# Splitting the first mixture's experts into two fp16 parts, and moving pieces of the dense loop, in a four-block network on one core

## The chip, the core and the metric

One core of a Trainium2 chip runs the whole network in one launch. The metric is the device time of one execution in microseconds (us). TensorE (PE in the rows) has two clock levels here, 1.2 and 2.4 GHz; the profile gives the granted clock as a share of the higher one (0.50 or 1.00, or a mean of both over a stretch).

## The reference, cut to what matters

Four residual blocks follow each other: a recurrent attention, a mixture of experts, a second recurrent attention with an MLP, and a second mixture. The change is in the second block and in the loop of the fourth:

```python
# block 2: N = 4096 tokens of C = 128, E = 8 experts, K = 2, at most CAP = 512 rows each, H = 512
disp = zeros((E, CAP, C)).at[ids_f, pos_c].add(xr * keep[:, None])        # scatter of tokens to experts
h    = relu(einsum('enc,ech->enh', disp, ew1) + eb1[:, None, :])
eo   = einsum('enh,ehc->enc', h, ew2) + eb2[:, None, :]
y    = eo[ids_f, pos_c] * (probs_f * keep)[:, None]                       # back to the tokens
# block 4: E = 16 experts, every token through all of them ("dense"), weighted by a top-4 softmax
for e in range(16): acc += (gelu(x @ w1[e] + b1[e]) @ w2[e] + b2[e]) * c[:, e]
```

## The kernel before

Every engine has its own program, written out by hand; engines wait for each other by semaphores that count steps (`S("name")`, `at(n)` is "step n is done", `at(n, k)` is "step n-k is done"). Each engine takes its instructions strictly in the order written. Tokens are handled in eight batches `b` of 512 (four tiles of 128).

**Routing and scatter (stage 5).** While PE, ACT and DVE work out the logits and places of a batch, POOL issues eight indirect DMAs for each batch (`scatter`, L563) that write rows into `disp` in DRAM. All engines end the stage together: `stage_end` drains an engine, adds to `stage_done`, and waits for the others. SP waits for the landing of all scatters and loads `disp` back as `xd` with four DMAs, two experts each (L439).

**First mixture (stage 6).** PE computes the spread bias `eb2` (L1499 with `spread`), transposes the rows of experts 0 and 1 (L1506), and then, for each expert `e`: `hidden0(e+1)` (four fp32 matmuls 128x512, one for each quarter `h` of the hidden units), `transpose_rows(e+2)`, `outputs0(e)` (four token tiles `t`, four fp32 matmuls 128x128 each). A tile of outputs alternates between two PSUM banks, so tile `t` waits for `eo` of two tiles before. ACT copies the transposed rows (L781) and applies the bias and relu (L788), in the order `hidden0(e)`, `xdT_copy(e+2)`. DVE adds the bias to each output tile (L1225). POOL scatters each tile of outputs to `y_rows` with an indirect DMA (L580). SP then fetches `y_rows` (L448).

**Second attention (stage 7 on).** DVE adds the fetched rows to the residual (`combine`, L1236) and takes the token statistics; ACT takes square roots (`deviations`, L803 and L804), DVE the reciprocals (`make_z`), ACT then scales (`make_h`, L811), PE transposes. On ACT, `deviations(0)` and `deviations(1)` both stand ahead of `make_h(0)`.

**Dense loop.** For each batch and each of 16 experts, PE does `hidden1(e+3)` (six fp16 matmuls 128x512: weights and tokens are already split in high and low parts) and `outputs1(e)` (24 fp16 matmuls 128x128); ACT applies the gelu (L972) and makes the high part (L976), POOL the low part (L638), DVE accumulates (L1452). The MLP and the routing of the next batch are cut in pieces that stand after certain values of `e`, by `if e == ...` on each engine: `hidden11`, `outputs11`, `transpose12`, `logits12` on PE; `gelu11` (L929) and others on ACT; `add_mlp`, `inverse_deviation`, `normalise12` (L1351) and others on DVE.

Of the kernel before, what the change touches and what calls it, by code (L numbers as in the profile page):

```python
# [18 lines left out]
def build(nc, I, out):  # L19
# [22 lines left out]
    with ctx:  # L42
# [79 lines left out]
        def at(n, k=0):  # L122
# [6 lines left out]
                    "rows5", "lg5_T", "xdT", "m0_hid",  "m1_cT", "m1_hid", "m1_high",  # L129
                    "xn7",  "kq_high", "v_copied7", "gk_copied", "sg_7", "gate_ln", "gate_high",  # L130
                    "o1_sq", "sg_silu",   "hid11", "w_high", "lg_exp", "z_std",
# [4 lines left out]
                    "gate_low", "yg1_ready", "z_added",   "mlp_added", "xn12", "x_low", "lg12_added", "lg_less", "z_stats"],  # L136
# [22 lines left out]
        s_eb2_mm, s_eb2 = sem("eb2_spread"), sem("eb2_copied")  # L159
        s_zeroed, s_eo = sem("rows_cleared"), sem("outputs_scattered")  # L160
        s_scattered = [sem(n) for n in ("first_tokens_scattered", "tokens_scattered")]
# [44 lines left out]
        rows5 = [A23[:, 2 * NT * RW * u:2 * NT * RW * (u + 1)].rearrange("p (k n c) -> p k n c", k=TOP0, c=RW)  # L206
                 for u in range(RING5)]
        rows5_int = [A23[:, 2 * NT * RW * u:2 * NT * RW * (u + 1)].bitcast(i32).rearrange("p (k n c) -> p k n c", k=TOP0, c=RW)
# [136 lines left out]
        xdT = halves(0)  # L345
# [9 lines left out]
        def _(sp):  # L355
# [79 lines left out]
            sp.wait_ge(s_scattered[0], 16 * TOP0 * NT)  # L435
            sp.wait_ge(s_scattered[1], 16 * TOP0 * NT * (B - 1))
# [26 lines left out]
        def _(pool):  # L463
# [83 lines left out]
            def write_ids(b):  # L547
                if b >= RING5:
                    pool.wait_ge(s_scattered[b % RING5], 16 * TOP0 * NT)
                elif b == RING5 // 2:  # L550
                    for k in range(B // 2):
                        pool.wait_ge(s_back[k], BACK[k])
                pool.tensor_copy(rows5_int[b % RING5][:, :, :, ID], out_ids[:, :, bts(b, NT)]).then_inc(S("ids5"), 1)

            def scatter(b):
# [4 lines left out]
                for t in range(NT):  # L560
                    for k in range(TOP0):
                        g = b * NT + t
                        pool.indirect_dma_start(out=disp[:, :], in_=rows5[b % RING5][:, k, t, :], in_offset=None,  # L563
                                                out_offset=bass.IndirectOffsetOnAxis(ap=slot_to[:, k, g:g + 1], axis=0),
                                                bounds_check=ROWS - 1, oob_is_err=False).then_inc(s_scattered[min(b, 1)], 16)
# [79 lines left out]
        def _(act):  # L645
# [88 lines left out]
            def xT5_copy(b):  # L734
# [4 lines left out]
                r = rows5[b % RING5]  # L739
# [21 lines left out]
            for b in range(B):  # L761
# [17 lines left out]
            def xdT_copy(e):  # L779
                act.wait_ge(S("trd"), at(e))  # L780
                A_(xdT[e % 2], bank(e % 2), ACT.Copy).then_inc(S("xdT"), 1)  # L781
# [9 lines left out]
            xdT_copy(0)  # L791
            xdT_copy(1)
# [173 lines left out]
            def all_experts(b, last_batch):  # L966
                for e in range(E1):
# [9 lines left out]
                    if not last_batch:  # L977
                        if e == 3:
                            hT11_copy(b + 1)
                        if e == 5:  # L980
# [3 lines left out]
                        if e == 12:  # L984
                            x_copies(b + 1)
                        if e == 14:
# [10 lines left out]
        def _(dve):  # L997
# [153 lines left out]
            def normalise5(b):  # L1151
# [3 lines left out]
                for t in range(NT):  # L1155
                    g = b * NT + t
                    last = TS(rows5[b % RING5][:, 0, t, 0:C], resid[:, g, :], x_mv[:, g, 0:1], x_rstd[:, g:g + 1], SUB, MUL)
# [52 lines left out]
            stage_end(dve, 5)  # L1210
# [4 lines left out]
            V.tensor_copy(eb2_rep, bank(6, 2).rearrange("p k (e c) -> p (k e) c", c=C)).then_inc(s_eb2, 1)  # L1215
# [6 lines left out]
            dve.wait_ge(s_eb2, 1)  # L1222
            for n in range(E0 * NT):
# [715 lines left out]
```

## Time and profile before

| | us |
|---|---|
| median of three runs (lowest to highest) | 1030.35 (1029.15 to 1031.43) |
| the profiled execution's own time | 1029.19 |
| its span in the trace | 1027.5 |
| stage 5's last scatter issued, to the first mixture's start on PE | 352.5 to 357.8 |
| first mixture on PE | 357.8 to 423.7 |
| last of its output scatters issued by POOL | 427.5 |
| dense loop's eight batches | about 617 to 1024 |

Times are from the start of the span. Busy time over the whole span: PE 837.6 us (82%), DVE 619.5 (60%), ACT 609.7 (59%), POOL 596.6 (58%). The share is a mean over stages that have different limits, so each part of the change is read in its own stage.

### The profile page before, as it was taken

How to read it: one execution, taken by the hardware profiler on the slowest of the kernel's cores; microseconds unless marked ns; L12 is line 12 of the kernel's file. 1: busy time of each engine (PE TensorE's matmuls, PEld its weight loads, DVE VectorE, ACT ScalarE, POOL GpSimd, SP SyncE). 2: the span in 40 equal slices, each digit the busy share in tenths (PEclk: the TensorE clock that was granted, in tenths of full speed). 3: DMA queues.
4: the chain of work that ended last, by engine and by line, in shares of the span. 5: the costliest groups of instructions: out<-in, count | busy, mean ns of one | idle time of the engine just before them, and what ended most of it. 6: DMA issues, size and time to landing. Idle time of an engine off the chain costs nothing.

```text
span 1027.5 us, 17302 instructions
## 1 busy us (share of the span) xinstructions
PE 837.6 (82%) x5766; PEld 499.9 (49%) x5766; DVE 619.5 (60%) x1916; ACT 609.7 (59%) x908; POOL 596.6 (58%) x382
## 2 busy tenths in 40 slices
PE   1988467558998199468589679999999999999998
PEld 1335112115443067422233255767676767676776
DVE  4419999973665111196588475756565656565564
ACT  1654233313444033169747448888888888888885
POOL 4004999720566524400487766676767676767685
PEclk9989798996999589879899788999999999999999
DMA  4699200008000210245000000000000000000000
GB/s 129 99 120 198 88 0 0 16 13 217 28 16 7 55 38 22 64 121 164 0 1 1 0 1 1 2 11 0 11 0 10 0 10 1 10 0 10 0 12 12
DMA packets 50130, 38.28 MB, mean 37 GB/s; under 512 B 5483, under 2 KB 42078, under 8 KB 50078
## 3 DMA queue, kind: packets, MB, share of 16 engines
q1 hardware_dynamic: 47006, 35.17, 15.4%
q0 software_dynamic: 3072, 2.51, 0.9%
q8 instruction: 21, 0.34, 0.2%
q14 instruction: 31, 0.25, 0.1%
HBM read 18.05 MB, written 14.88 MB: 32 GB/s over the span
## 4 chain that ended last, share of the span: by engine, by line
PE 50%; DVE 10%; issue 6%; POOL 5%; ACT 4%; POOLq 3%; DMA 1%; SPq 0%; DVEq 0%; ACTq 0%
PE PS L1499 48%; POOLq L178 3%; DVE resid L1452 2%; PE PS L1506 2%; POOL scratch L591 1%; POOL disp L563 1%; ACT scratch L811 1%; DVE scratch L1289 1%; DVE scratch L1351 1%; POOL scratch L596 1%; POOL A L616 1%; DVE stats L1328 1%; POOL scratch L638 1%; ACT scratch L929 0%; DVE resid L1236 0%
## 5 line engine op out<-in xcount | busy, mean ns | idle before, releaser
L638 POOL TENSOR_TENSOR scratch<-scratch 128x1024 f16<-128x1024 f32 x128 | 272.7, 2133 | 120.5 <-ACT scratch L976 118.6
L1452 DVE SCALAR_TENSOR_TENSOR resid<-PS,coef,resid 128x128 f32<-128x128 f32 x512 | 144.1, 344 | 156.3 <-PE PS L1499 155.1
L1499 PEld LDWEIGHTS PS<-A,scratch 128*128 128x128 f16 (+1 forms) x3328 | 211.1, 105 | 30.4 <-POOL scratch L638 0.7
L1499 PE MATMUL PS<-A,scratch 128*128 128x128 f16 (+1 forms) x3328 | 222.0, 224 | 0.0
L1499 PE MATMUL PS<-A 128*128 (+1 forms) x768 | 188.6, 383 | 0.0
L972 ACT ACTIVATE scratch<-PS,cols 128x512 f32<-128x512 f32 x256 | 163.6, 683 | 31.7 <-PE PS L1499 19.1
L1499 PE MATMUL PS<-scratch,ident 128*128 128x512 f32 x176 | 97.0, 675 | 64.6 <-DVE scratch L1103 53.7
L976 ACT ACTIVATE scratch<-scratch 128x1024 f16<-128x1024 f32 x128 | 135.3, 1057 | 6.0 <-ACT scratch L972 1.6
L526 POOL TENSOR_TENSOR scratch<-A 128x1024 f32<-128x1024 f32 x32 | 76.6, 2403 | 88.9 <-DVE A L1079 75.7
L1499 PEld LDWEIGHTS PS<-A 128*128 128x128 f16 x768 | 72.3, 99 | 72.3 <-issue 9.1
L1499 PEld LDWEIGHTS PS<-scratch,ident 128*128 128x128 f32 x176 | 32.0, 204 | 123.7 <-DVE scratch L1103 83.2
L563 POOL DMA_INDIRECT disp<-A,scratch x64 | 62.7, 980 | 48.8 <-DVE scratch L1191 31.1
L591 POOL TENSOR_TENSOR scratch<-scratch,A 128x1024 f32<-128x1024 f32 x16 | 37.7, 2357 | 83.2 <-ACT scratch L875 70.7
L1094 DVE TENSOR_TENSOR_SCAN PS<-PS,scratch 128x512 f32<-128x512 f32 x64 | 74.9, 1217 | 2.9 <-POOL scratch L526 0.9
L1506 PE MATMUL PS<-ident,scratch 128*128 128x128 f32 x128 | 22.2, 302 | 55.7 <-ACT scratch L811 25.3
L1499 PE MATMUL PS<-scratch,w_r 128*8 128x512 f32 (+1 forms) x128 | 62.1, 621 | 5.9 <-ACT scratch L747 5.0
L580 POOL DMA_INDIRECT y_rows<-A x32 | 31.1, 971 | 44.9 <-DVE A L1225 39.4
L1499 PE MATMUL PS<-A,pickg 128*128 128x512 f16 x192 | 47.6, 400 | 10.0 <-ACT scratch L875 3.6
L717 ACT ACTIVATE PS<-A 128x512 f32<-128x512 f32 x40 | 24.0, 601 | 49.1 <-DVE PS L1094 48.6
L1506 PEld LDWEIGHTS PS<-ident,scratch 128*128 128x128 f32 x128 | 15.5, 153 | 67.5 <-issue 54.1
L1289 DVE TENSOR_TENSOR_SCAN scratch<-PS,scratch 128x512 f32<-128x512 f32 x32 | 37.4, 1208 | 12.4 <-PE PS L1499 11.9
L1225 DVE TENSOR_TENSOR A<-PS,A 128x128 f32<-128x128 f32 x32 | 9.3, 292 | 50.8 <-PE PS L1499 50.8
(272 smaller groups left out, 1261.0 us busy)
## 6 DMA issues: line engine op xcount, KB each, us to landing
A<-A SPq DMA_DIRECT2D x22, 256.0 KB, 5.6
y_rows<-zeros SPq DMA_DIRECT2D x8, 512.0 KB, 6.0
A<-y_rows SPq DMA_DIRECT2D x16, 256.0 KB, 3.6
disp<-zeros SPq DMA_DIRECT2D x4, 528.0 KB, 20.6
A<-disp SPq DMA_DIRECT2D x4, 528.0 KB, 6.0
resid<-in_L_attn_x SPq DMA_DIRECT2D x8, 256.0 KB, 4.8
A<-scratch SPq DMA_DIRECT2D x8, 256.0 KB, 4.5
A<-in_L_ffn_ew SPq DMA_DIRECT2D x1, 2048.0 KB, 12.4
```

The source lines that it names most:

```text
L526: pool.tensor_tensor(c_ring[n % 3], bkR[:, 2 * p:2 * p + 2, :], vR[:, i, :].unsqueeze(1).to_broadcast([128, 2, T]), MUL).then_inc(S("r0_c" ...
L563: pool.indirect_dma_start(out=disp[:, :], in_=rows5[b % RING5][:, k, t, :], in_offset=None, out_offset=bass.IndirectOffsetOnAxis(ap=slot_t ...
L580: pool.indirect_dma_start(out=y_rows[:, :], in_=eo[:, ex * NT + t, :], in_offset=None, out_offset=bass.IndirectOffsetOnAxis(ap=xd[:, ex * ...
L591: pool.tensor_tensor(cbuf[n % 2], cs[n % 2], v1[:, bts(b, T)].unsqueeze(1).to_broadcast([128, 2, T]), MUL).then_inc(S("r_c"), 1)
L638: pool.tensor_tensor(h_low[n % 4], h_full[n % 2], h_high[n % 4], SUB).then_inc(S("m1_low"), 1)
L972: A_(h_full[e % 2][:, h * T:(h + 1) * T], bank((e * HC1 + h) % 4), ACT.Gelu, scale=1.0 / SCALE, bias=cols[:, MB1 + e * HC1 + h:MB1 + e * H ...
L976: A_(h_high[e % 4], h_full[e % 2], ACT.Copy).then_inc(S("m1_high"), 1)
L1094: V.tensor_tensor_scan(out=bank(2 + 2 * (n % 2) + u), data0=bank(u), data1=c_ring[n % 3][:, u, :], initial=0.0, op0=MUL, op1=ADD).then_inc ...
L1289: last = V.tensor_tensor_scan(out=state[:, j, :], data0=bank(2 + j), data1=cbuf[n % 2][:, j, :], initial=0.0, op0=MUL, op1=ADD)
L1452: last = STT(out=resid[:, g, :], in0=bank(4 + e % 2)[:, t * C:(t + 1) * C], scalar=coef[:, t, e:e + 1], in1=resid[:, g, :], op0=MUL, op1=ADD)
L1499: return nc.tensor.matmul(o, l, r, start=start, stop=stop)
L1506: last = nc.tensor.transpose(tile(dst, t), src[:, t, :], ident[:, :])
```

## The change

Four things. **(1)** Both weights of the first mixture are split into a high fp16 part (ACT, scaled) and the rest as a low fp16 part (DVE), six of eight pieces at the end of stage 5 and two inside stage 6; the ring of scatter rows moves within its buffer to leave room. The rows and the hidden values are split too, and each fp32 matmul becomes three fp16 ones (high x high, high x low, low x high). **(2)** The bias `eb2` is spread and copied at the end of stage 5, the coefficients too, and POOL adds to `stage_done` without a drain. **(3)** A square root on ACT behind stage 6 loads its table early; the DVE scalars of `make_z` become `scalars7`, which for batch 0 stands ahead of `combine(1)`. **(4)** In the dense loop most pieces of the next batch stand one expert later.

```diff
@@ POOL
             def write_ids(b):
                 if b >= RING5:
-                    pool.wait_ge(s_scattered[b % RING5], 16 * TOP0 * NT)
+                    pool.wait_ge(s_scattered[0], 16 * TOP0 * NT * 4)
...
-                if b == RING5 - 4:
+                if b == 4:
                     write_ids(B - 1)
-            stage_end(pool, 5)
+            pool.sem_inc(stage_done, 1)
@@ ACT
-            stage_end(act, 5)
-
+            def weights0_high(k):
+                hl, w = ((e0_hl1, e0w1), (e0_hl2, e0w2.rearrange("p e i c -> p e (i c)")))[k // 4]
+                two = slice(2 * (k % 4), 2 * (k % 4) + 2)
+                A_(hl[:, two, 0, :], w[:, two, :], ACT.Copy, scale=SCALE).then_inc(S("e0_high"), 1)
...
+            act.wait_ge(s_scattered[1], 16 * TOP0 * NT * (B - 5))
+            for k in range(6):
+                weights0_high(k)
+            stage_end(act, 5)
...
+                    act.wait_ge(S("m0_low"), at(n, 4))
                     act.wait_ge(S("m0_hid_mm"), at(n))
-                    A_(hid[e % 2][:, h, :], bank(2 + h), ACT.Relu,
+                    A_(hid_full[n % 4], bank(2 + h), ACT.Relu, scale=1.0 / SCALE,
                        bias=cols[:, EB1 + n:EB1 + n + 1]).then_inc(S("m0_hid"), 1)
+                    if h < 2:
+                        act.wait_ge(S("m0_hid"), at(n))
+                        A_(hid_hl[e % 2][:, 0, h, :], hid_full[n % 4], ACT.Copy).then_inc(S("m0_high"), 1)
...
             for e in range(E0):
                 hidden0(e)
                 if e < E0 - 2:
-                    xdT_copy(e + 2)
+                    xd_high(e + 2)
+                if e == 0:
+                    act.wait_ge(s_scattered[2], 16 * TOP0 * NT)
+                    weights0_high(6)
+                if e == 1:
+                    weights0_high(7)
             stage_end(act, 6)
+            A_(nm7[:, 0:1], epsc[:, 0:1], ACT.Sqrt)
@@ DVE
+            def xd_low(e):
+                dve.wait_ge(S("xd_high"), at(e))
+                TT(xd_hl[e % 2][:, 1, :], bank(e % 2), xd_hl[e % 2][:, 0, :], SUB).then_inc(S("xdT"), 1)
+
+            def hidden0_low(e, h):
...
+                if h < 2:
+                    dve.wait_ge(S("m0_high"), at(2 * e + h))
+                else:
+                    dve.wait_ge(S("m0_hid"), at(n))
+                    st.done(V.tensor_copy(high, hid_full[n % 4]))
+                TT(low, hid_full[n % 4], high, SUB).then_inc(S("m0_low"), 1)
...
+            for e in range(E0):
+                if e < E0 - 1:
+                    hidden0_low(e + 1, 0)
+                    hidden0_low(e + 1, 1)
+                if e < E0 - 2:
+                    xd_low(e + 2)
+                outputs0(e * NT)
+                if e < E0 - 1:
+                    hidden0_low(e + 1, 2)
+                outputs0(e * NT + 1)
+                if e < E0 - 1:
+                    hidden0_low(e + 1, 3)
+                outputs0(e * NT + 2)
+                outputs0(e * NT + 3)
+                if e in (1, 2):
+                    weights0_low(5 + e)
...
             combine(0)
+            scalars7(0)
             combine(1)
             make_z(0)
+            scalars7(1)
@@ PE
                     pe.wait_ge(S("m0_hid"), at(e * HC0 + h, HC0))
-                    mm(bank(2 + h), e0w1[:, e, h * 128:(h + 1) * 128], xdT[e % 2]).then_inc(S("m0_hid_mm"), 1)
+                    for k, (sw, sx) in enumerate(PARTS):
+                        last = mm(bank(2 + h), tile(e0_hl1[:, e, sw, :], h), xd_hl[e % 2][:, sx, :],
+                                  start=k == 0, stop=k == len(PARTS) - 1)
+                    last.then_inc(S("m0_hid_mm"), 1)
...
-                pe.wait_ge(S("m0_hid"), at(e * HC0 + HC0 - 1))
+                pe.wait_ge(S("m0_low"), at(e * HC0 + HC0 - 1))
@@ dense loop, ACT, then DVE, then PE
-                        if e == 5:
+                        if e == 4:
                             gelu11(b + 1, 0)
...
-                        if e == 6:
+                        if e == 7:
                             add_mlp(b + 1)
-                        if e == 7:
+                        if e == 8:
                             inverse_deviation(mv_x[:, :, 1], r_x, rx_P)
-                        if e == 8:
+                        if e == 9:
                             normalise12(b + 1)
...
-                        if e == 3:
+                        if e == 4:
                             hidden11(b + 1, 1)
-                        if e == 5:
+                        if e == 6:
                             outputs11(b + 1)
-                        if e == 9:
+                        if e == 10:
                             transpose12(b + 1)
```

**ACT in the first mixture.** The rows start with the copies of experts 0 and 1 and go on to the copy that stands ahead of expert 1's relus. Before (L781 is `xdT_copy`, L788 the relu):

```order
L781 ACTIVATE scratch<-PS 128x512 [waits trd] x2
L788 ACTIVATE scratch<-PS,cols 128x512 [waits m0_hid_mm,m0_out_mm]
L788 ACTIVATE scratch<-PS,cols 128x512 [waits m0_hid_mm] x3
L781 ACTIVATE scratch<-PS 128x512 [waits trd]
L788 ACTIVATE scratch<-PS,cols 128x512 [waits m0_hid_mm,m0_out_mm]
```

and now (L798 is `xd_high`, L806 the relu, L810 the high part of a hidden quarter, L784 a piece of the weights):

```order
L798 ACTIVATE scratch<-PS 128x512 [waits trd]
L806 ACTIVATE scratch<-PS,cols 128x512 [waits m0_hid_mm,m0_low,m0_out_mm]
L810 ACTIVATE scratch<-scratch 128x512 [waits m0_hid]
L806 ACTIVATE scratch<-PS,cols 128x512 [waits m0_hid_mm,m0_low]
L810 ACTIVATE scratch<-scratch 128x512 [waits m0_hid]
L806 ACTIVATE scratch<-PS,cols 128x512 [waits m0_hid_mm,m0_low] x2
L798 ACTIVATE scratch<-PS 128x512 [waits trd]
L784 ACTIVATE A<-A 128x2x512 [waits last_tokens_scattered]
L806 ACTIVATE scratch<-PS,cols 128x512 [waits m0_hid_mm,m0_low,m0_out_mm]
```

The copy of the rows of expert `e+2`, which waits for their transposes, still stands ahead of the relus of expert `e+1`; each of two relus has a dependent copy behind it.

**DVE in the first mixture.** Before, all 32 output tiles follow each other:

```order
L1225 TENSOR_TENSOR A<-PS,A 128x128 [waits m0_out_mm,eb2_copied]
L1225 TENSOR_TENSOR A<-PS,A 128x128 [waits m0_out_mm] x31
```

Now one turn (L1272 is the low part of a hidden quarter, L1261 `xd_low`, L1276 an output tile, L1271 the high part that DVE makes) reads:

```order
L1272 TENSOR_TENSOR scratch<-scratch 128x512 [waits m0_high,m0_out_mm] x2
L1261 TENSOR_TENSOR scratch<-PS,scratch 128x512 [waits xd_high]
L1276 SCALAR_TENSOR_TENSOR A<-PS,A 128x128 [waits m0_out_mm]
L1271 CAST scratch<-scratch 128x512 [waits m0_hid,m0_out_mm]
L1272 TENSOR_TENSOR scratch<-scratch 128x512 [waits dve_steps]
L1276 SCALAR_TENSOR_TENSOR A<-PS,A 128x128 [waits m0_out_mm]
L1271 CAST scratch<-scratch 128x512 [waits m0_hid,m0_out_mm]
L1272 TENSOR_TENSOR scratch<-scratch 128x512 [waits dve_steps]
L1276 SCALAR_TENSOR_TENSOR A<-PS,A 128x128 [waits m0_out_mm] x2
```

The first output tile of expert `e` has moved behind two low parts of expert `e+1` and the low part of the rows of expert `e+2`, the second behind two more steps.

**PE, one turn now** (`hidden0(e+1)`, its first quarter alone; `transpose_rows(e+2)`; three of the four tiles of `outputs0(e)`):

```order
L1577 MATMUL PS<-scratch,A 128x512 [waits m0_hid,e0_low,xdT]
L1577 MATMUL PS<-scratch,A 128x512 x2
...
L1584 MATMUL PS<-ident,A 128x128 [waits xdT,o_by_token_then_disp1]
L1584 MATMUL PS<-ident,A 128x128 x3
L1577 MATMUL PS<-A,scratch 128x128 [waits eo,e0_low,m0_low]
L1577 MATMUL PS<-A,scratch 128x128 x11
L1577 MATMUL PS<-A,scratch 128x128 [waits eo]
L1577 MATMUL PS<-A,scratch 128x128 x11
L1577 MATMUL PS<-A,scratch 128x128 [waits eo]
```

The order of hidden quarters, transposes and output tiles is that of before; a quarter has three matmuls 128x512 in place of one in fp32, a tile twelve 128x128 in place of four.

## Rows read from the trace of the kernel before

**Rows 1.** Chain that ended last, 340 to 430: start, us, what.

```profile
344.40 13.39 POOLq L178
...
372.32 7.01 PE PS L1499 x40
...
379.77 7.01 PE PS L1499 x40
```

**Rows 2.** Timeline, 350 to 364: start us, us, engine, line, idle before and releaser.

```profile
351.51 0.97 POOL L563 DMA_INDIRECT disp<-A,scratch  x1 [0.30 <-issue]
353.68 3.84 SPq L439 DMA_DIRECT2D A<-disp  x4
...
361.54 1.97 PE L1506 MATMUL PS<-ident,A 128*128 128x128 f32 x8
```

**Rows 3.** Line L439: SP's four loads of `xd`.

```profile
DMA to landing us min/median/max: 4.1/6.0/7.2
```

**Rows 4.** Timeline of one turn of the first mixture, and POOL's last scatter.

```profile
379.17 0.60 PE L1506 MATMUL PS<-ident,A 128*128 128x128 f32 x4
...
379.61 3.74 PE L1499 MATMUL PS<-A,scratch 128*128 128x128 f32 x32
379.81 0.60 ACT L781 ACTIVATE scratch<-PS 128x512 f32<-128x512 f32 x1 [4.54 <-PE PS L1506]
380.30 2.41 ACT L788 ACTIVATE scratch<-PS,cols 128x512 f32<-128x512 f32 x4
380.70 0.29 DVE L1225 TENSOR_TENSOR A<-PS,A 128x128 f32<-128x128 f32 x1 [4.47 <-PE PS L1499]
...
383.18 3.60 PE L1499 MATMUL PS<-scratch,A 128*128 128x512 f32 x8
...
427.49 0.97 POOL L580 DMA_INDIRECT y_rows<-A  x1 [0.30 <-issue]
```

**Rows 5.** Timeline elsewhere: operations of the sizes that the change adds.

```profile
489.45 0.58 ACT L825 ACTIVATE A<-PS 128x512 f16<-128x512 f32 x1
...
493.68 0.63 ACT L856 ACTIVATE A<-A 128x512 f16<-128x512 f32 x1
...
494.35 0.69 DVE L1267 TENSOR_TENSOR A<-A 128x512 f16<-128x512 f32 x1 [2.99 <-ACT A L856]
...
728.69 1.50 PE L1499 MATMUL PS<-A,scratch 128*128 128x128 f16 x24
```

**Rows 6.** The page's groups: busy us, mean ns of one, then idle before.

```profile
L976 ACT ACTIVATE scratch<-scratch 128x1024 f16<-128x1024 f32 x128 | 135.3, 1057 | 6.0 <-ACT scratch L972 1.6
```

**Rows 7.** Stretches: length, busy us of five engines, PEclk, DMA.

```profile
366.00:368.00 2.00, 2.00 (x6) 0.98 (x5) 0.00 (x0) 1.26 (x3) 0.00 (x0) 0.94 0.00 0
...
427.00:428.00 1.00, 0.00 (x0) 0.00 (x0) 0.00 (x0) 0.00 (x0) 0.69 (x2) 0.83 0.18 66
...
512.00:514.00 2.00, 0.31 (x1) 0.14 (x2) 1.97 (x3) 1.97 (x3) 0.31 (x1) 0.75 0.00 0
514.00:516.00 2.00, 2.00 (x6) 0.73 (x5) 1.72 (x2) 1.02 (x2) 2.00 (x1) 0.50 0.00 0
516.00:518.00 2.00, 1.99 (x8) 0.77 (x7) 2.00 (x3) 1.06 (x2) 1.72 (x2) 0.90 0.00 0
```

**Rows 8.** Timeline at the start of the second attention.

```profile
438.57 2.28 DVE L1236 SCALAR_TENSOR_TENSOR resid<-A,scratch,resid 128x128 f32<-128x128 f32 x8
438.73 1.28 ACT L803 ACT_TABLE_LOAD   x1 [21.44 <-DVE scratch L1135]
...
442.20 0.30 ACT L803 ACTIVATE scratch<-scratch,epsc 128x4 f32<-128x4 f32 x1 [1.69 <-DVE scratch L1135]
...
444.32 1.09 PE L1506 MATMUL PS<-ident,scratch 128*128 128x128 f32 x4 [20.61 <-ACT scratch L811]
```

**Rows 9.** PE's waits in 632 to 1028: us in total, times, longest.

```profile
PE PS L1499 <- ACT scratch L929: 6.6, 7, 1.5
PE PS L1506 <- DVE scratch L1351: 5.3, 7, 0.8
```

More of the change, by code:

```diff
@@ L343, in build @@
         carry = carve(8)[:, 128:136]
-        xdT = halves(0)
+        xd_hl = [v.bitcast(f16).rearrange("p (s t) -> p s t", s=2) for v in halves(0)]
+        hid_full = halves(1) + halves(6)
+        hid_hl = [carve(2 * u + 2, 2).bitcast(f16).rearrange("p (s i t) -> p s i t", s=2, i=4) for u in range(2)]
+        e0_hl1 = A2[:, :].bitcast(f16).rearrange("p (e s n) -> p e s n", e=E0, s=2)
+        e0_hl2 = A3[:, :].bitcast(f16).rearrange("p (e s n) -> p e s n", e=E0, s=2)
+        PARTS = ((0, 0), (0, 1), (1, 0))
         r7 = carve(7)[:, 688:688 + 2 * TILES].rearrange("p (s n) -> p s n", s=2)
@@ L1209, in _, with weights0_low @@
             place_picks(B - 1, 1)
-            stage_end(dve, 5)
             TT(tmpa[:, :], top0[:, 1, :], top0[:, 0, :], SUB).then_inc(s_diff, 1)
             dve.wait_ge(s_eb2_mm, 1)
-            V.tensor_copy(eb2_rep, bank(6, 2).rearrange("p k (e c) -> p (k e) c", c=C)).then_inc(s_eb2, 1)
+            st.done(V.tensor_copy(eb2_rep, bank(6, 2).rearrange("p k (e c) -> p (k e) c", c=C)))
+            def weights0_low(k):
+                hl, w = ((e0_hl1, e0w1), (e0_hl2, e0w2.rearrange("p e i c -> p e (i c)")))[k // 4]
+                two = slice(2 * (k % 4), 2 * (k % 4) + 2)
+                dve.wait_ge(S("e0_high"), at(k))
+                STT(out=hl[:, two, 1, :], in0=w[:, two, :], scalar=SCALE, in1=hl[:, two, 0, :],
+                    op0=MUL, op1=SUB).then_inc(S("e0_low"), 1)
+            for k in range(6):
+                weights0_low(k)
             dve.wait_ge(s_exp, 1)
@@ L1221, in _, with outputs0 @@
             TT(coef0[:, 1, :], keep[:, 1, :], tmpb[:, :], MUL)
-            dve.wait_ge(s_eb2, 1)
-            for n in range(E0 * NT):
-                dve.wait_ge(S("m0_out_mm"), at(n))
-                TT(eo[:, n, :], bank(6 + n % 2)[:, 0:C], eb2_rep[:, n // NT, :], ADD).then_inc(S("eo"), 1)
+            stage_end(dve, 5)
+            def xd_low(e):
+                dve.wait_ge(S("xd_high"), at(e))
+                TT(xd_hl[e % 2][:, 1, :], bank(e % 2), xd_hl[e % 2][:, 0, :], SUB).then_inc(S("xdT"), 1)
+            def hidden0_low(e, h):
+                n = e * HC0 + h
+                high, low = hid_hl[e % 2][:, 0, h, :], hid_hl[e % 2][:, 1, h, :]
+                dve.wait_ge(S("m0_out_mm"), at(e * NT + NT - 1, 2 * NT))
+                if h < 2:
[4 more added lines that the diff above has]
+                TT(low, hid_full[n % 4], high, SUB).then_inc(S("m0_low"), 1)
+            def outputs0(n):
+                dve.wait_ge(S("m0_out_mm"), at(n))
+                STT(out=eo[:, n, :], in0=bank(6 + n % 2)[:, 0:C], scalar=1.0 / SCALE, in1=eb2_rep[:, n // NT, :],
+                    op0=MUL, op1=ADD).then_inc(S("eo"), 1)
+            xd_low(0)
+            xd_low(1)
+            for h in range(HC0):
+                hidden0_low(0, h)
+            for e in range(E0):
[14 more added lines that the diff above has]
+                    weights0_low(5 + e)
             stage_end(dve, 6)
@@ L1242, in combine, with scalars7 @@
                 token_stats(b).then_inc(S("x_var"), 1)
-            def make_z(b):
+            def scalars7(b):
                 dve.wait_ge(S("x_std"), B + at(b))
@@ L1278, in _ @@
                 if b + 2 < B:
+                    scalars7(b + 2)
                     make_z(b + 2)
@@ L1600, in transpose5 @@
                 pe.wait_ge(S("xT_copied"), B + at(b, 1))
-                transposes(bank(1), rows5[b % RING5][:, 0, :, 0:C]).then_inc(S("transposed"), 1)
+                transposes(bank(1), rows5[RING_OF[b]][:, 0, :, 0:C]).then_inc(S("transposed"), 1)
             def count_picks(b, u):
@@ L1659, in _ @@
             count_picks(B - 1, 1)
+            pe.wait_ge(S("o_std"), at(B - 1))
+            pe.wait_ge(S("slots"), at(B - 1))
+            for e in range(E0):
+                last = mm(tile(bank(6 + e // 4), e % 4), spread[:, e, :], eb2[:, :])
+            last.then_inc(s_eb2_mm, 1)
             stage_end(pe, 5)
```

75 lines of the change are left out of this document (39 added, 36 removed).

## The prediction

> **What bounds the kernel now.** I read the chain of waits first, to see which engine each stage waits for, then the timeline of the stages that the change touches, then the waits of PE in the dense loop.
>
> Behind stage 5 the chain stands 13.39 us on POOL's queue, to 357.79 [rows 1]: everybody waits for POOL's drain behind the scatters. Only then comes `eb2`, and the transposes start at 361.54 [rows 2], 3.75 us later.
>
> In the first mixture PE is the bound. Two successive groups of 40 matmuls start at 372.32 and 379.77 [rows 1], so a turn is 7.45 us: transposes of .44 (379.17 to 379.61), outputs of 32 passes in about 3.57 (379.61 to 383.18), hidden for the rest, 3.44 [rows 4]. PE waits for nothing here. POOL needs .97 + .30 for a scatter [rows 4], 5.1 us for a turn's four. ACT copies `xd` once the transposes are done and before the relus that could start earlier (its wait of 4.54 us [rows 4]); the 3.57 us of outputs behind the transposes hide that.
>
> In the dense loop PE waits 6.6 us in all for `gelu11` and 5.3 us for `normalise12` [rows 9].
>
> **Part 1a, the weights' split.** Six ACT copies of 128x1024, 1.06 us each by the nearest row [rows 6], come to 6.4, and the last of the six low parts on DVE follows by at most 2 x .69 [rows 5]. They can start when the middle batches have landed. The last scatter is issued at 352.48, SP's loads follow at 353.68 [rows 2], and the first lands 4.1 later [rows 3], at 357.8. I put the last low part at 354; nothing on the path until 357.8 needs it. Had I the cover wrong by the whole, it is 4 us. `write_ids(7)` comes later on POOL, under .3 us in a gap between batches: nothing.
>
> **Part 2.** `eb2`, its copy and the coefficients go under the scatters; with POOL's drain gone, the transposes can start at 357.8 instead of 361.54: -3.7 us at this seam. It cannot be more, since the loads land at 357.8.
>
> **Part 1b, a turn of the mixture.** An fp32 pass of 512 columns costs 3.44/16 = .215, one of 128 columns 3.57/64 = .056 (an fp32 matmul counted as four passes, since the 24 fp16 matmuls of 128 in 1.50 us [rows 5] give .063 apiece). PE's own work becomes 12 x .215 = 2.58, transposes .44, 48 x .056 = 2.69 (.67 a tile): 5.7 in place of 7.45. The turn would be 5.7 if PE stayed the bound. But the order closes a ring: tile 2 of `outputs0(e)` waits for `eo` of tile 0; on DVE that stands behind the low parts 0 and 1 of expert e+1 and behind `xd_low(e+2)`; these need ACT's copies, and ACT's relus of e+1 stand behind `xd_high(e+2)`, which waits for the transposes, which stand behind all of `hidden0(e+1)`. In order, from the start of `hidden0(e+1)`:
>
> hidden 2.58; transposes .44; `xd_high` .60, relu 0 .60, relu 1 .60 (L781 and 2.41/4 of L788 [rows 4]); copies 0 and 1 at .63; low part 1 and `xd_low` .69 each (ACT and DVE rows of 512 columns [rows 5]); `eo` 0 .29 [rows 4]: 7.75 us until tile 2 may start. Behind `eo` 0 DVE makes a cast, low part 2 (.69) and `eo` 1 (.29), and then tile 3 takes .67. The cast (fp32 to fp16, 512 columns) has no row on DVE: at least .29 (the 128-column operation), at most .69 (the same columns with two operands); I take .45. Turn: 9.85, say 9.9. If each DVE step of 512 is nearer .55 it is 9.3; hand-overs of .04 to .1 each make it at most 10.7.
>
> The sum at full clock: from 357.8, transposes of one expert at half clock .98 (1.97/2 [rows 2]), `xd_high` .58, `xd_low` .69, hand-overs .2: `hidden0(0)` starts at 360.3. Its 12 passes at half clock take 12 x .43, to 365.4. Six turns of 9.9 and two pieces of the weights left for ACT (1.06 each [rows 6]) stand in this ring: 426.9. The last turn has no transposes; its first `eo` comes some 6.4 later, at 433.3; POOL has eight scatters left, the last starting 7 x 1.27 + .1 later, at 442.3. Before it was 427.49 [rows 4]: **+14.8**, the 3.7 of part 2 already in it.
>
> **The clock.** In such a turn PE stops from 4.4 (tiles 0 and 1 done) to 7.75, works .67, and stops again to 9.2. The trace shows what this does. After the first mixture the clock is 0.83 in 427 to 428, 4 us after PE stopped [rows 7]. In 512 to 514 PE worked .31 of 2 us, and the clock was 0.75; it was 0.50 in 514 to 516 with PE fully busy, and back only in 516 to 518 at 0.90 [rows 7], so PE worked some 2.7 us at half clock. At the mixture's start it was worse: PE worked from 357.8 and full clock came at about 366.2 (0.94 in 366 to 368 [rows 7]). So I expect the low level in every turn. Work of 2.7 us at half clock costs 1.35; if all that is on the ring (2.58 + .44 + .67) ran at half clock, it would cost 3.7. I take 1.8, nearer to the stretch at 512, whose pause is like this one, but above it, as a second pause follows. Six turns and the start of the seventh: **+11.3** (8 to 22). The mixture then ends with POOL's last scatter at about 453.6, +26.1.
>
> The Trainium skill, "TensorE: Matmul & The Clock Gate", section "HAM oscillation — how this bites in real kernels", speaks against this change: short bursts of matmuls between waits throttle the engine again at each turn. Where PE falls silent in this trace, the fall at 427 agrees. By that rule the sum is the 1050.7 below, without it 1039.4.
>
> **Part 3, second attention.** The early table load takes the 1.28 us at 438.73 off ACT, but ACT's `deviations(1)`, ahead of `make_h(0)`, starts at 442.20 when `combine(1)` on DVE is done [rows 8], so nothing is won. `scalars7(0)` now stands ahead of `combine(1)`, which ran from 438.57: DVE waits for the two square roots of batch 0 (from 438.73, .30 each [rows 8]) and makes its scalars in some .2: about .9 later. The transposes at 444.32 [rows 8] move by **+.9** against the fetch (bounds -1.3, the table's load, and +1.3).
>
> The Trainium skill, "ScalarE: Activation LUTs", section "What ACT_TABLE_LOAD costs", gives about 2.66 us for a switch with its drain. Here the load's row has 1.28; by the page preloading would give 2.7 back, and the sum below would be about 1047.
>
> **Part 4, dense loop.** `hidden11(b+1, 1)` stands one expert later, `gelu11` one earlier: two experts more between them, some 3.2 us each (617 to 1024 over 128 of them), where the longest wait is 1.5 us [rows 9]. I take **-5.5** of the 6.6 (bounds 0 and -6.6). `add_mlp`, `inverse_deviation`, `normalise12` and `transpose12` all move by one, so the seven waits of about .77 stay.
>
> **Sum.** 26.1 + .9 - 5.5 = +21.5 on the profiled execution's 1029.19: 1050.7. The median of the runs before lies 1.2 above that execution; between the two I say 1051.
>
> **Rivals.** *The clock stays full:* .67 us of work between the pauses might hold it. Then 1029.2 + 14.8 + .9 - 5.5 = 1039.4 (1036 with turns of 9.3). For it: the longest pause, 3.4, is shorter than the 4 at 427. Against it: the stretch at 512.
>
> *Faster:* the ring doesn't close, because the low parts are ready long before DVE comes to them; the turn is the larger of PE's 5.7 and POOL's 5.1. From 365.4, seven turns of 5.7 and the last outputs end POOL at about 409, 18 us earlier, and the total is 1029.2 - 18 + .9 - 5.5 = 1006. It decides below a turn of about 8 us: with 8.3 at full clock the 14.8 falls to 5.2 and only balances part 4. For it: every engine's own work in a turn is under 6 us. Against it: the order on ACT and DVE as written, and ACT's wait of 4.54 [rows 4], which shows that the transposes already hold the relus back.
>
> *The dense loop gives nothing,* since `gelu11` one expert earlier delays a gelu of the experts that PE waits for: 1056. For it: ACT has its own order, in which the high parts stand behind each gelu. Against it: ACT idles only 6.0 us in all ahead of its 128 high parts [rows 6], and nobody is shown waiting for them.
>
> *More at half clock:* 3.7 a turn gives 1062.
>
> **Chances.** The forecast with more or less of the half clock .62 (1045 to 1057 holds most of it); full clock .19; nothing from the dense loop .06; most at half clock .05; the faster rival .06, .02 near the break-even. A measurement here can tell about 0.2%, 2 us. So faster .06, same .02, slower .92. The range from 1034 (full clock, short turns) to 1062 (half clock almost throughout) leaves out the faster rival and a rest of both ends.
>
> **What the changed profile would show.** Right: stage 6's transposes at about 358; a turn of 11 to 12 us, with PE waiting 3 us or more for DVE's `eo` at the third tile and under 1 us at the fourth; ACT's first relu of an expert waiting for PE's transposes; the granted clock under 1.00 in each turn; POOL's last `y_rows` scatter near 453; the wait on `gelu11` gone, that on `normalise12` still there seven times. Wrong: PE busy throughout the mixture and turns under 8 us; weights' low parts that arrive after 357.8; a clock of 1.00 through the mixture; a new wait of PE in the dense loop.

## The result, and the profile after

| | before | after |
|---|---|---|
| median (lowest to highest), 8 runs each | 1028.87 us (1028.10 to 1031.69) | 1052.80 us (1051.63 to 1054.89) |
| ratio, 95% interval | | 1.0228 [1.0214, 1.0243] |
| profiled execution, its span | 1029.19, 1027.5 | 1054.12, 1052.4 |

The change makes the kernel 2.3% slower; 1051 was forecast, in a range of 1034 to 1062. The sum comes out, but three of its terms are off by 2 to 4 us, and one that it lacks makes up for them.

The profiled execution after is late before the change has done anything but move the ring of scatter rows: its first scatter of stage 5 starts at 267.31, that of before at 264.37. The other profiled executions here, of changed kernels and of kernels without the change, start it between 263.79 and 266.83, so those 2.9 us are spread between executions. Places are therefore compared below by their distance from the first scatter; "+87.1" is 87.1 us behind it.

| from the first scatter | before | after |
|---|---|---|
| last scatter of stage 5 starts | +87.1 | +89.2 |
| transposes of the first mixture | +97.2 | +95.5 |
| last scatter to `y_rows` starts | +163.1 | +186.3 |
| POOL's drain behind it ends | +166.8 | +195.2 |
| first transposes of the second attention | +180.0 | +209.4 |
| end of the span | +763.1 | +785.1 |

Counted so, the change costs 22.0 us. The medians differ by 23.9; the 1.9 us between the two are no more than executions of one kernel differ.

The rows of after. First the end of stage 5 in the timeline (start, us, engine, line, operation; idle time before it and releaser in brackets):

```profile
348.07 0.97 POOL L571 DMA_INDIRECT disp<-A,scratch  x1 [0.31 <-issue]
348.36 6.90 DVE L1245 SCALAR_TENSOR_TENSOR A<-A 128x1024 f16<-128x1024 f32 x6
349.35 1.07 POOL L571 DMA_INDIRECT disp<-A,scratch  x1 [0.30 <-issue]
350.73 1.97 POOL L571 DMA_INDIRECT disp<-A,scratch  x1 [0.30 <-issue]
353.00 1.97 POOL L571 DMA_INDIRECT disp<-A,scratch  x1 [0.30 <-issue]
355.27 0.97 POOL L571 DMA_INDIRECT disp<-A,scratch  x1 [0.30 <-issue]
...
362.80 1.94 PE L1584 MATMUL PS<-ident,A 128*128 128x128 f32 x8 [15.74 <-DMA A<-disp]
```

While DVE makes the six low parts of the weights, two scatters take 1.97 us in place of .97. `eb2` is done by then, and the transposes start as soon as the loads have landed, but these come 2.1 us late.

One turn of the mixture, from the same view:

```profile
384.46 1.50 PE L1577 MATMUL PS<-A,scratch 128*128 128x128 f16 x24
384.66 0.60 ACT L798 ACTIVATE scratch<-PS 128x512 f16<-128x512 f32 x1 [6.81 <-PE PS L1584]
385.16 1.05 ACT L784 ACTIVATE A<-A 128x1024 f16<-128x1024 f32 x1
386.10 0.68 ACT L806 ACTIVATE scratch<-PS,cols 128x512 f32<-128x512 f32 x1
...
388.78 0.69 DVE L1272 TENSOR_TENSOR scratch<-scratch 128x512 f16<-128x512 f32 x1 [0.54 <-ACT scratch L810]
389.39 0.68 DVE L1261 TENSOR_TENSOR scratch<-PS,scratch 128x512 f16<-128x512 f32 x1
389.99 0.28 DVE L1276 SCALAR_TENSOR_TENSOR A<-PS,A 128x128 f32<-128x128 f32 x1
...
390.33 2.74 PE L1577 MATMUL PS<-A,scratch 128*128 128x128 f16 x24 [4.37 <-DVE A L1276]
391.05 1.13 POOL L588 DMA_INDIRECT y_rows<-A  x1 [7.02 <-DVE A L1276]
...
402.20 2.73 PE L1577 MATMUL PS<-A,scratch 128*128 128x128 f16 x24 [3.42 <-DVE A L1276]
```

PE has tiles 0 and 1 done at 385.96 and waits 4.37 us for the first `eo`, which stands on DVE behind the low part (L1272) and `xd_low` (L1261), and these behind ACT's row of copies and relus. That is the ring of the prediction, link by link. This turn has one of the two pieces of the weights in it (L784, 1.05 us); in the four turns without one PE waits 3.42 us, as in the last row. PE's waits over the whole mixture (us, times, longest):

```profile
PE PS L1577 <- DVE A L1276: 23.9, 10, 4.4
```

Stretches of that turn (length; busy PE, PE's weight loads, DVE, ACT, POOL; granted clock; DMA):

```profile
384.00:386.00 2.00, 1.97 (x29) 1.75 (x27) 0.00 (x0) 1.34 (x2) 0.03 (x1) 1.00 0.01 0
386.00:388.00 2.00, 0.00 (x0) 0.00 (x0) 0.45 (x1) 1.97 (x4) 0.00 (x0) 1.00 0.02 4
388.00:390.00 2.00, 0.00 (x0) 0.00 (x0) 1.46 (x4) 1.80 (x4) 0.00 (x0) 0.71 0.00 0
390.00:392.00 2.00, 1.67 (x16) 1.61 (x17) 1.93 (x7) 0.00 (x0) 0.95 (x1) 0.50 0.00 0
392.00:394.00 2.00, 2.00 (x14) 1.32 (x12) 1.69 (x4) 0.00 (x0) 1.39 (x3) 0.50 0.08 22
394.00:396.00 2.00, 2.00 (x7) 0.72 (x6) 0.53 (x1) 0.00 (x0) 1.70 (x2) 0.58 0.01 0
396.00:398.00 2.00, 2.00 (x22) 1.56 (x21) 0.00 (x0) 0.52 (x2) 0.65 (x1) 1.00 0.02 1
```

PE stands still from 386 on, the clock falls within 388 to 390, and the next `hidden0` is worked off at 0.50 until shortly before 396. The same happens in every turn.

At the end of the mixture the chain shows (start, us, what):

```profile
449.80 0.97 POOL y_rows L588
450.77 11.76 POOLq L178
463.00 3.27 DMA A<-y_rows
```

POOL's last scatter starts at 453.63 and takes .97, so its drain lasts from 454.60 to 462.53: 7.9 us. Before, the chain has the same three pieces, with the last scatter at 427.49 [rows 4] and this one behind it:

```profile
424.89 6.26 POOLq L178
```

There the drain lasts from 428.46 to 431.15: 2.7 us. The prediction has no term for that.

Behind it the dense loop; PE's waits in 655 to 1052:

```profile
PE PS L1584 <- DVE scratch L1429: 5.6, 7, 1.0
```

Of the two waits of before [rows 9] the one on `gelu11` is gone and the one on `normalise12` has stayed.

### The profile page after: what moved, and what is told of

It is laid out like the page before. It is cut to its first block, busy times and chain, and to the rows that moved or that the text cites. A ratio compares the mean times of both kernels' runs of the same rounds, so it can differ in the third digit from the quotient of the medians.

```text
span 1052.4 us, 17774 instructions
## 1 busy us (share of the span) xinstructions
PE 837.3 (80%) x5926; PEld 497.6 (47%) x5926; DVE 664.7 (63%) x1980; ACT 620.0 (59%) x927; POOL 601.2 (57%) x382
## 4 chain that ended last, share of the span: by engine, by line
PE 50%; DVE 11%; ACT 5%; issue 5%; POOL 4%; POOLq 2%; DMA 1%; SPq 0%; DVEq 0%; ACTq 0%
PE PS L1577 48%; DVE resid L1530 2%; PE PS L1584 2%; POOLq L178 2%; POOL disp L571 2%; POOL scratch L599 1%; ACT scratch L838 1%; DVE scratch L1429 1%; DVE scratch L1367 1%; ACT scratch L806 1%; POOL scratch L604 1%; DVE stats L1406 1%; DVE resid L1444 0%; DVE scratch L1261 0%; ACT scratch L810 0%
## 5 line engine op out<-in xcount | busy, mean ns | idle before, releaser
L1577 PE MATMUL PS<-A,scratch 128*128 128x128 f16 x3456 | 223.4, 223 | 23.9 <-DVE A L1276 23.9
L1577 PEld LDWEIGHTS PS<-A,scratch 128*128 128x128 f16 x3456 | 209.5, 99 | 56.6 <-DVE A L1276 25.6
L588 POOL DMA_INDIRECT y_rows<-A x32 | 33.5, 1046 | 63.6 <-DVE A L1276 57.8
L1272 DVE TENSOR_TENSOR scratch<-scratch 128x512 f16<-128x512 f32 x32 | 22.2, 692 | 39.0 <-ACT scratch L810 38.5
```

The source lines that it names most:

```text
L588: pool.indirect_dma_start(out=y_rows[:, :], in_=eo[:, ex * NT + t, :], in_offset=None, out_offset=bass.IndirectOffsetOnAxis(ap=xd[:, ex * ...
L1577: return nc.tensor.matmul(o, l, r, start=start, stop=stop)
```

## The experiments

**Output tiles first.** In the changed kernel, the order of a turn on DVE:

```diff
             for e in range(E0):
-                if e < E0 - 1:
-                    hidden0_low(e + 1, 0)
-                    hidden0_low(e + 1, 1)
                 if e < E0 - 2:
                     xd_low(e + 2)
                 outputs0(e * NT)
-                if e < E0 - 1:
-                    hidden0_low(e + 1, 2)
                 outputs0(e * NT + 1)
                 if e < E0 - 1:
-                    hidden0_low(e + 1, 3)
+                    hidden0_low(e + 1, 0)
                 outputs0(e * NT + 2)
                 outputs0(e * NT + 3)
+                if e < E0 - 1:
+                    hidden0_low(e + 1, 1)
+                    hidden0_low(e + 1, 2)
+                    hidden0_low(e + 1, 3)
```

> On DVE the output tiles of expert e go ahead of the low parts of expert e+1, only xd_low(e+2) stays ahead of them. Theory A (the turn is the ring over DVE's order, and the clock falls because of its pause): tile 2 no longer waits 4.3 us, the turn falls from some 11 us to 6 to 6.5, near PE's own 5.7, the granted clock stays at 1.00 in the turns, and POOL's last y_rows scatter comes some 30 us earlier; the time is about 1022. Theory B (the turn is long because the split adds work to ACT and DVE and the clock is low whatever the order): turns of 9 us or more, a time of 1040 or more.

Measured: 1022.53 us (1021.92 to 1022.92), 0.9922 [0.9904, 0.9941] of before. The same instructions in another order on one engine are worth 30 us. The start of `hidden0` from turn to turn, in the timeline:

```profile
380.76 2.95 PE L1576 MATMUL PS<-scratch,A 128*128 128x512 f16 x12
...
387.95 2.75 PE L1576 MATMUL PS<-scratch,A 128*128 128x512 f16 x12
...
394.51 2.75 PE L1576 MATMUL PS<-scratch,A 128*128 128x512 f16 x12
```

Turns of 7.2, 6.6 and then 6.2 us (400.66 is the next). These three as one stretch have a granted clock of 1.00:

```profile
380.76:400.66 19.90, 18.33 (x196) 12.74 (x193) 17.64 (x37) 13.17 (x23) 13.07 (x13) 1.00 0.09 30
```

The last scatter starts at +156.5 in place of +186.3. Theory A holds.

**A filler in PE's pause.** This adds matmuls whose result nobody uses:

```diff
                 for t in range(NT):
+                    if t == 2 and e < E0 - 1:
+                        for k in range(48):
+                            mm(bank((e + 1) % 2)[:, 0:C], tile(hid_hl[e % 2][:, 0, 0, :], 0), tile(e0_hl2[:, e, 0, :], 0))
                     pe.wait_ge(S("eo"), at(e * NT + t, 2))
```

> PE makes 48 more matmuls of 128 columns (3.0 us at full clock) in each pause ahead of output tile 2, into a bank that nobody reads then; this adds work whose result is not used. Theory A (part of the turn is the low clock that follows the pause): the clock stays at 1.00 in the turns, a turn falls from some 10.9 us to 9.5 to 9.9, the wait for eo behind the filler is about 1.2 us, and the time falls by 6 to 9 us, to 1044 to 1047. Theory B (the clock costs nothing on the ring): the turn stays near 10.9 us and the time at 1052.8, or rises if the filler is longer than the pause.

Measured: 1042.42 us (1042.18 to 1045.96). PE does more and the kernel is 10 us faster than the changed one. Tile 2 of two successive turns:

```profile
386.66 0.84 PE L1577 MATMUL PS<-A,scratch 128*128 128x128 f16 x12 [1.69 <-DVE A L1276]
...
396.56 0.84 PE L1577 MATMUL PS<-A,scratch 128*128 128x128 f16 x12 [0.75 <-DVE A L1276]
```

and the stretch between them:

```profile
386.66:396.56 9.90, 8.73 (x112) 7.01 (x113) 5.97 (x13) 4.17 (x7) 4.29 (x4) 1.00 0.02 5
```

A turn of 9.90 us, like the three behind it, and the clock is 1.00 throughout: this is the ring alone. Without the filler the four turns in which ACT makes no piece of the weights take 11.87, 11.06, 10.66 and 12.14 (the first `eo` at 389.99, 401.86, 412.92, 423.58 and 435.72), so the clock costs 1.5 us a turn in the mean. The last scatter moves from +186.3 to +178.7, 7.6 us; the rest of the 10 is within what these runs leave open. The time lies below the expected 1044, and the wait behind the filler is .75 us where 1.2 was expected.

**POOL drains where nobody waits.** In the changed kernel, one line behind stage 5:

```diff
             pool.sem_inc(stage_done, 1)
+            pool.drain()
```

> POOL drains right behind its last scatter of stage 5, and nobody waits for that. Theory A (a drain of POOL takes some .083 us for each indirect DMA issued since the drain before: 5.3 us behind 64 in stage 5 of the kernel before, 2.7 behind 32 in its stage 6, 7.9 behind 96 in the changed kernel): the drain in the gap takes about 5.3 us, POOL has 20 us to spare there, and the one at the end of stage 6 falls from 7.9 to 2.7 us; the time falls by 5.2 us, to 1047.6. Theory B (the long drain comes from what DVE or the DMA engines do at the end of stage 6): the drain stays near 7.9 us and the time at 1052.8.

Measured: 1047.44 us (1045.86 to 1048.48), 5.4 less than the changed kernel. In the chain:

```profile
449.74 6.52 POOLq L178
456.72 3.20 DMA A<-y_rows
```

The last scatter ends at 453.57 and the drain at 456.26: 2.7 us in place of 7.9. Theory A holds for the end of stage 6; how long the new drain in the gap takes no row shows. So the drain that part 2 takes off the end of stage 5 had not gone: with the 64 scatters of stage 5 still open, the next drain paid for all 96.

**More drains, in the kernel before:**

```diff
                 scatter(b)
+                if b < 5:
+                    pool.drain()
...
                                             bounds_check=YROWS - 1, oob_is_err=False).then_inc(s_eo, 16)
+                if ex < 6:
+                    pool.drain()
```

> The kernel before, with additional drains of POOL behind the first five batches of stage 5 and behind each of the first six experts of stage 6. Theory A (.083 us for each scatter since the drain before): the drain that ends stage 5 falls from 5.3 to 2.0 us (24 scatters), so eb2 starts near 354.5 and the transposes near 358.2 in place of 361.5; the one that ends stage 6 falls from 2.7 to .7 us (8 scatters); the time falls by 5 us, to about 1025. Theory B (a drain waits for the landing of the last scatter): both drains last as long as before, and the time stays or rises by what the added drains hold up.

Measured: 1031.21 us, 1.0012 [1.0002, 1.0022]: not faster. The final drains did shrink, to 2.2 us behind 24 scatters and 1.65 behind 8. But the added ones were not free. A pause between two batches, of which before shows 1.53 us:

```profile
301.54 0.97 POOL L563 DMA_INDIRECT disp<-A,scratch  x1 [2.57 <-issue]
```

Five of them put the last scatter of stage 5 at +92.0 in place of +87.1. POOL waits for DVE in that pause, and with a drain in it the pause grows by 1 us; behind the fifth batch its scatters follow each other without a pause, so the delay stays. Theory A is right in that the last drains shrink, near its number behind 24 scatters (2.0) but not behind 8 (.7), and wrong in the time.

**The low parts of the weights behind the scatters.** First four of the six, behind DVE's end of the stage:

```diff
-            for k in range(6):
+            for k in range(2):
                 weights0_low(k)
...
+            for k in range(2, 6):
+                weights0_low(k)
             xd_low(0)
```

> Of the six low parts of the weights only two stay under the scatters, four go behind DVE's end of stage 5, into the 5 us in which the loads of xd are under way. Theory A (DVE's low parts hold up POOL's scatters: two of 1.97 us in place of .97): all scatters take .97 to 1.1 us, the last one starts 2.0 us earlier against the first, the transposes of stage 6 start 2.0 us earlier, and the time falls by 1 to 2 us. Theory B (the long scatters have another cause, such as the DMA queue): two scatters stay near 2 us, and the time stays or rises by the part of the 4.6 us of low parts that is now in front of xd_low, up to 1 us.

Measured: 1052.12 us (1048.20 to 1054.70), not to be told from the changed kernel. DVE got to the end of the stage sooner than intended: POOL's increment of `stage_done` did not wait for its queued scatters, so the four parts still ran beside the last two, and one of these took 1.96 us. All six, with a wait for the landing of the last scatter ahead of them:

```diff
+            dve.wait_ge(s_scattered[2], 16 * TOP0 * NT)
+            for k in range(6):
+                weights0_low(k)
             xd_low(0)
```

> The changed kernel, with all six low parts of the weights behind the landing of the last scatter. Theory A (DVE's low parts hold up POOL's scatters, as the run with four of them moved showed in part): no scatter of the last two batches over 1.1 us, the last one starts 87.1 us after the first, as in the kernel before, in place of 89.2; the transposes come 2 us earlier against the first scatter, 93.4 in place of 95.5. Theory B (POOL's own queue or the moved rows make the scatters long): 89 us, with two scatters near 2 us. The six low parts then stand in front of xd_low, so that the first hidden quarter gains about 1 us of it.

Timeline of this run:

```profile
351.92 0.97 POOL L571 DMA_INDIRECT disp<-A,scratch  x1 [0.30 <-issue]
353.20 0.97 POOL L571 DMA_INDIRECT disp<-A,scratch  x1 [0.30 <-issue]
...
355.39 6.90 DVE L1245 SCALAR_TENSOR_TENSOR A<-A 128x1024 f16<-128x1024 f32 x6 [7.17 <-DMA disp<-A,scratch]
359.46 1.94 PE L1585 MATMUL PS<-ident,A 128*128 128x128 f32 x8 [13.66 <-DMA A<-disp]
```

The first scatter is at 266.02: the last at +87.2, the transposes at +93.4, no scatter of the last two batches over 1.02 us. Theory A holds for the cause. For the end of the mixture it buys nothing (last scatter to `y_rows` at +186.7; one run of 1053.29 us): the 1.2 us by which `hidden0(0)` is earlier go again in the mixture. PE's first 24 passes of 512 columns take 7.59 us there, 6.78 in the changed kernel, which is .8 of it: the clock rises to 1.00 some 4.6 us behind their start there, 2.9 us in the changed kernel. In the next four turns the 12 passes of `hidden0` take 3.72, 4.34, 3.44 and 2.98 us in place of 3.32, 4.14, 3.34 and 2.93, .75 us more in all, which is nearly the rest. So the clock takes back what the earlier start gave.

**Scalars behind `combine(1)`**, in the changed kernel:

```diff
             combine(0)
-            scalars7(0)
             combine(1)
+            scalars7(0)
```

> The changed kernel, with the scalars of batch 0 behind combine(1) again; the early square root stays. Theory A (DVE's wait for the square roots is what moves the second attention): from the landing of the first fetch to the first transposes 9.3 us or less, as before, in place of 10.3; the time falls by about 1 us, to 1052, which the runs can hardly tell. Theory B (the added us lies elsewhere): it stays at 10.3.

Measured: 1051.35 us (1051.22 to 1052.47). In the trace:

```profile
463.92 2.32 DVE L1309 SCALAR_TENSOR_TENSOR resid<-A,scratch,resid 128x128 f32<-128x128 f32 x8 [16.83 <-DMA A<-y_rows]
...
473.24 1.09 PE L1584 MATMUL PS<-ident,scratch 128*128 128x128 f32 x4 [26.48 <-ACT scratch L838]
```

9.32 us from the first combine to the transposes. The rows for before (its transposes at 444.32 are in [rows 8]) and for the changed kernel:

```profile
435.02 2.31 DVE L1236 SCALAR_TENSOR_TENSOR resid<-A,scratch,resid 128x128 f32<-128x128 f32 x8 [10.98 <-DMA A<-y_rows]
```

```profile
466.37 2.31 DVE L1309 SCALAR_TENSOR_TENSOR resid<-A,scratch,resid 128x128 f32<-128x128 f32 x8 [16.77 <-DMA A<-y_rows]
...
476.66 1.09 PE L1584 MATMUL PS<-ident,scratch 128*128 128x128 f32 x4 [27.39 <-ACT scratch L838]
```

9.30 us before, 10.29 in the changed kernel. Theory A holds; with the early table load still in place, that load wins nothing.

**The dense loop's places alone**, in the kernel before: all of those in the change's diff, of which here one of each engine:

```diff
-                        if e == 5:
+                        if e == 4:
                             gelu11(b + 1, 0)
...
-                        if e == 6:
+                        if e == 7:
                             add_mlp(b + 1)
...
-                        if e == 3:
+                        if e == 4:
                             hidden11(b + 1, 1)
```

> The kernel before, with nothing changed but the places of the pieces in the dense loop. Theory A (part 4 as predicted: the wait on gelu11 goes, that on normalise12 stays): PE's waits in the loop fall from 12.3 to some 5.7 us, and the time falls by 5.5 to 8 us, to about 1023. Theory B (the gain that the changed kernel shows behind 444 comes from the stages before): no change beyond 2 us.

Measured: 1022.73 us (1020.19 to 1024.20), 0.9924 [0.9911, 0.9938] of before: -7.1 us. PE's waits in the loop:

```profile
PE PS L1506 <- DVE scratch L1351: 5.3, 7, 0.8
PE PS L1499 <- DVE A L1377: 0.4, 1, 0.4
```

The 6.6 us of `gelu11` are gone and nothing took their place. Theory A holds, nearer its upper end.

**Towards a faster kernel.** The outputs first, the early drain, drains behind six experts, four low parts behind stage 5 and the scalars moved back, together; new in it:

```diff
                                             bounds_check=YROWS - 1, oob_is_err=False).then_inc(s_eo, 16)
+                if ex < 6:
+                    pool.drain()
```

> The changed kernel with the output tiles first on DVE, the early drain and drains behind six experts, four low parts of the weights behind stage 5, and the scalars behind combine(1). Theory A (the effects measured apart add up): 1022.5 as with the outputs first, less 5.2 for the drain of stage 5, 2.0 for those of stage 6, 1 to 1.5 for the low parts, .9 for the scalars: 1013, and faster than the kernel before by 1.6%. Theory B (POOL or the clock becomes the next bound): 1018 or more, with PE waiting in the mixture for something that the run with the outputs first did not show.

Measured: 1017.97 us, 0.9886 [0.9869, 0.9904] of before, but 5 over the expected 1013. The chain runs through POOL's own drains behind the experts:

```profile
387.62 1.40 POOLq L594
395.58 1.28 POOLq L594
402.67 1.28 POOLq L594
408.71 1.18 POOLq L594
```

A drain of four scatters takes some 1.3 us, not 4 x .083. Theory A fails. Of theory B the part on POOL is borne out; a new wait of PE is not there: in the mixture it waits 5.4 us for DVE's low parts, 4.7 in the run with the outputs first. Without these drains (the two added lines taken out again):

> The run with all three, less the drains behind single experts. Theory A (a drain of few scatters has a price of its own: POOL's pause between experts is 2.1 to 2.6 us there, with drains of some 1.3 us in it that hold up the next scatter, so they cost more than the 1.0 us by which the last drain was shorter): the last scatter comes 2.5 us earlier against the first, the drain at the end is 2.7 again in place of 1.7, and the time falls by 1.5 us, to 1016.5. Theory B (PE or DVE set the turn there, and POOL's drains are hidden): the last scatter stays and the time rises by 1.0 us, to 1019.

Measured: 1017.17 us (1015.50 to 1017.26), 0.9874 [0.9857, 0.9891] of before. The last scatter comes at +156.9 in place of +159.0 and the drain is 2.7 again: net 1.1 us in the trace, which the times don't resolve. Against the run with the outputs first, the early drain (5.2 us of drain) and the scalars (1.0) show in the trace as they did alone; the four moved low parts give nothing, since the last scatter came at +156.5 there.

And with no split at all: the kernel before, with the dense loop's places and this at the end of stage 5 (the `eb2` matmuls on PE, their copy and the coefficients on DVE, the exponential on ACT all move ahead of `stage_end`):

```diff
-            stage_end(pool, 5)
+            pool.sem_inc(stage_done, 1)
+            pool.drain()
...
+            for e in range(E0):
+                last = mm(tile(bank(6 + e // 4), e % 4), spread[:, e, :], eb2[:, :])
+            last.then_inc(s_eb2_mm, 1)
             stage_end(pe, 5)
```

> The kernel before with the dense loop's places and with eb2, its copy and the coefficients at the end of stage 5, where POOL no longer drains before the stage ends but right behind it; the mixture stays in fp32. Theory A (the seam gains what the chain shows): the transposes start when the loads of xd have landed, 3.7 us earlier against the first scatter than before, the turn stays 7.45 us, and the time is 1022.7 less 3.7 = 1019; the split, with the outputs first, is then worth 2 to 3 us more. Theory B (the seam is bound by something else, as by DVE's coefficients): no more than 1 us.

Measured: 1018.32 us (1017.26 to 1019.17), 0.9881 [0.9864, 0.9899] of before. The transposes start at +93.5 in place of +97.2, 3.6 us earlier: the seam as forecast. Theory A holds; that the split in a good order is worth more is open, since the medians of these two versions differ by 1 us and their ranges touch (in the two traces it is 2.3 us, from the first scatter to the end). Both beat both kernels.

## Why the prediction was right, term by term

**The ring** was forecast at 9.9 us a turn at full clock; the filler shows 9.90. That it closes, and where, is in the rows of the turn, and that it takes DVE's order to close it is shown by the outputs first. The rival by which PE's 5.7 us would set the turn became true only with that order, and nearly: 6.2 us.

**The clock** was taken at 1.8 us a turn, nearest to the stretch at 512 [rows 7], with 1.35 to 3.7 as bounds; it costs 1.5. For the whole mixture the term of +11.3 measured 7.6, by the last scatter with the filler and without it. The rival of a full clock, 1039.4, lacked the drain's 5.2 as the forecast did; the filler's 1042.4 less that is 1037. The Trainium skill, "TensorE: Matmul & The Clock Gate", section "HAM oscillation — how this bites in real kernels", describes such a fall, at each wait for a DMA between bursts of matmuls; the trace agrees, with 0.50 in each turn behind waits of 3.4 us and more for DVE, and 1.00 once the pause is filled.

**The seam** was forecast at -3.7 and measured -1.7. The step that failed is "nothing on the path until 357.8 needs it": nothing waited for the low parts, but they held up POOL's scatters, by 2.1 us. I had asked who waits for the added work and not whom it disturbs. Without the split, 3.6 are there.

**The drain** is a term that the sum lacked: +5.2. "with POOL's drain gone" took the wait as removed; it was put off to the next drain.

**The second attention**: +.9 forecast, +1.0 measured, by the mechanism named.

**The dense loop**: -5.5 forecast, -7.1 alone and -7.4 in the changed kernel; the wait of 6.6 went as a whole, the other stayed.

Together: from the first scatter the last `y_rows` scatter moved by +23.2 (26.1 forecast), the drain by +5.2 (0), the second attention by +1.0, and what follows by -7.4: +22.0, where 21.5 was forecast. Against the forecast the clock is -3.7, the seam +2.0, the drain +5.2, the loop -1.9, and the rest of the mixture -1.3 (with the filler its start takes .7 less than was summed up, and its end .5). That these cancel to within a us is luck, and so is the last scatter at 453.63 where 453.6 was forecast, since this execution ran 2.9 late. The mechanism of the two large terms, the ring and the clock, is not luck; the range would have held with any one of the errors alone.

## What to carry to other kernels

When work is split into more steps, write down one turn with every engine's order and follow the ring, not the sums: here each engine had some 6 us of work or less and the turn took 11 to 12, and moving the low parts behind the output tiles gave back 30 us. A pause of TensorE can cost twice, once as it is and once in the clock behind it: here 1.5 us a turn. A drain that is taken away has to be looked for at the next one, and work put "under" another engine's DMAs has to be looked at for what it does to them.

## What the runs showed of the hardware

**POOL's drain grows with the indirect DMAs since the last one.** From the end of the last scatter: 96 scatters 7.93 us (the changed kernel, and 7.93 with the outputs first), 64 scatters 5.31 (before, stage 5) and 5.33, 32 scatters 2.69 (before, stage 6, and four more runs), 24 scatters 2.17, 8 scatters 1.65. Between 32 and 96 that is .082 us for each ((7.93 - 2.69)/64); below, it doesn't fall as far. What the drain does in that time no run shows.

**DVE's low parts, which have two operands in SBUF, stretch POOL's indirect DMAs**: 1.97 us in place of .97 beside the 128x1024 operations with fp16 output, 1.13 beside a low part and a cast of 512 columns (391.05 in the turn above), while a copy of 128x1024 out of PSUM in the same stage left them at .97. With the low parts moved away they are back at .97. Whether the two operands or the fp16 output do it no run separates. The Trainium skill, "SBUF — State Buffer", section "🔬 SBUF: two separate sides", says that a DMA issued by POOL can be starved by DVE through a port that both share. The effect agrees; that it comes by this port no run here shows. Its section "Who interferes with whom" tells of a probe in which `tensor_tensor` did not stall a DMA; the operation here is a `scalar_tensor_tensor`, and the scatter beside it took twice as long.

**POOL's semaphore increment ran ahead of its queued scatters**: with four low parts moved, DVE was let past the end of stage 5 at 349.53, while POOL's last two scatters start at 350.49 and 351.91.
